# First tokens loaded by batch, a shorter warm-up, and a last norm shared with GpSimd

### What is the reference?

```python
def _layernorm(x, eps=1e-05):
    m, v = jnp.mean(x, -1, keepdims=True), jnp.var(x, -1, keepdims=True)
    return (x - m) / jnp.sqrt(v + eps)

# 1: causal attention, 16 heads of 128
q, k, v = (jnp.einsum('bsd,hed->bhse', x, W) for W in (W_Q, W_K, W_V))
scores = jnp.where(causal, -1e9, jnp.einsum('bhse,bhme->bhsm', q, k) / sqrt(128))
z = jnp.einsum('bhsm,bhme->bhse', softmax(scores), v)
x = _layernorm(x + jnp.einsum('bhse,hde->bsd', z, W_O))

# 2: a learned adjacency of 256 x 256 per batch, from ctx (4, 256, 64)
sim = mean over heads of (ctx @ Wq.T) (ctx @ Wk.T).T / sqrt(16)
A = sigmoid(sim) * (sim >= its row's 76th largest)
x = _layernorm(x + (1 - g) * x + g * (A + A.T) / 2)

# 3: 32 experts of width 96, gated, with routing weights `combine` from a top-8 router
for wgu, wd, cw in experts:
    g, u = split(x @ wgu.T)
    y += (silu(g) * u) @ wd.T * cw[:, None]
x = _layernorm(x + y)
```

### Which lines change?

The first half's tokens come in four loads of 256 columns (batch 0, then batch 1, two halves of the width each) with a semaphore for each, and are copied and subtracted in four pieces in that order. The first head fill is made in two groups of 256 columns; the other fills keep 512. Four warm-up matmuls are left of five. In every slot the exponential of the second 256 score columns goes ahead of that of the first 128 and waits for its own mask alone. Of the last norm of batch 2, ScalarE makes tile 4 and GpSimd makes tile 5 after its own two tiles; the store of a batch waits for both. Three top-k steps move from slot 56 to slot 57.

```diff
-TOPK_OF_SLOT.update({35: 0, 36: 3, 42: 0, 43: 0, 45: 2, 46: 2})
+TOPK_OF_SLOT.update({56: 0, 57: 3, 35: 0, 36: 3, 42: 0, 43: 0, 45: 2, 46: 2})
...
             def load_xt(c):
-                wait(sp, xt_lo_done, KC * c)
-                for d in range(KC):
-                    sp.dma_start(xt_raw[:, d, :], x_t[:, d, c * BLK:(c + 1) * BLK]).then_inc(in_xt[d], 16)
+
+                wait(sp, xt_lo_done, HB * KC * c)
+                for at, n in ((0, SEQ), (SEQ, SEQ)) if c == 0 else ((0, BLK),):
+                    for d in range(KC):
+                        sp.dma_start(xt_raw[:, d, at:at + n], x_t[:, d, c * BLK + at:c * BLK + at + n]).then_inc(in_xt[KC * (at // SEQ) + d], 16)
...
-            sp.wait_ge(in_xt[0], 16)
+            sp.wait_ge(in_xt[KC], 16)
             load_piece("v", 0)
-            sp.wait_ge(in_xt[1], 16)
+            sp.wait_ge(in_xt[KC + 1], 16)
...
             for b in (1, 0, 2):
-                sp.wait_ge(y_done[b], 1)
+                sp.wait_ge(y_done[b], 1 if b == 1 else 2)
...
-            for t in (0, 1):
-                ins = pool.tensor_scalar(xs[:, t, :], xs[:, t, :], mv[:, t, 0:1], rstd[:, t:t + 1], ALU.subtract, ALU.mult)
-            ins.then_inc(y_done[0], 1)
+            for t in (0, 1, 5):
+                if t == 5:
+                    pool.wait_ge(rstd_done[2], 2)
+                pool.tensor_scalar(xs[:, t, :], xs[:, t, :], mv[:, t, 0:1], rstd[:, t:t + 1], ALU.subtract, ALU.mult).then_inc(y_done[t // 2], 1)
...
             def exponent(n):
-                act.wait_ge(masked, 2 * n + 2)
                 wait(act, norm_done, 2 * n)
-                for j, part in enumerate((slice(0, P), slice(P, 3 * P))):
+                for j, part in ((1, slice(P, 3 * P)), (0, slice(0, P))):
+                    act.wait_ge(masked, 2 * n + (2, 1)[j])
                     act.activation(probs[:, part], s_neg[:, part], ACT.Exp, bias=row_min[:, j:j + 1], scale=-1.0,
                                    accum_out=row_sum[:, j:j + 1]).then_inc(exp_done, 1)
...
-            for d in range(KC):
-                tokens_hi(0, d)
+            for b in FIRST:
+                for d in range(KC):
+                    first_tokens_hi(b, d)
...
-                for t in (2 * b, 2 * b + 1):
+                for t in (2 * b, 2 * b + 1)[:2 if b in FIRST else 1]:
                     ins = act.activation(xs[:, t, :], xs[:, t, :], ACT.Identity, bias=shift[:, t:t + 1], scale=rstd[:, t:t + 1])
...
-            for d in range(KC):
-                tokens_lo(0, d)
+            for b in FIRST:
+                for d in range(KC):
+                    dve.wait_ge(xt_hi_done, KC * b + d + 1)
+                    part = slice(b * SEQ, (b + 1) * SEQ)
+                    minus_hi(xt_lo[:, d, part], xt_raw[:, d, part], xt_hi[:, d, part]).then_inc(xt_lo_done, 1)
...
-                    s, part = "qk".index(what[0]), slice(c * BLK, (c + 1) * BLK)
-                    for d in range(KC):
-                        pe.wait_ge(xt_lo_done, KC * c + d + 1)
-                        ins = three(bank, (hi[:, s, d, :], lo[:, s, d, :]), (xt_hi[:, d, part], xt_lo[:, d, part]), d == 0, d == KC - 1)
+                    s, size = "qk".index(what[0]), SEQ if f == HEAD_FILLS[0] else BLK
+                    for at in range(c * BLK, (c + 1) * BLK, size):
+                        part, to = slice(at, at + size), slice(at - c * BLK, at - c * BLK + size)
+                        for d in range(KC):
+                            pe.wait_ge(xt_lo_done, KC * (at // SEQ) + d + 1 if size == SEQ else HB * KC + (d + 1) * c)
+                            ins = three(bank[:, to], (hi[:, s, d, :], lo[:, s, d, :]), (xt_hi[:, d, part], xt_lo[:, d, part]),
+                                        to.start == 0 and d == 0, to.stop == BLK and d == KC - 1)
...
-            for n in range(5):
+            for n in range(4):
                 pe.matmul(bank_f[0][:, 0:2 * P], ident[:], mask[:], start=True, stop=True)
```

More of the change, by code:

```diff
@@ L312, in program @@
         in_x, in_ctx, in_wctx, in_gam, in_gate, in_sim = sem_each("in_x in_ctx in_wctx in_gam in_gate in_sim")
-        (in_xt,) = sem_each("in_xt", KC)
+        (in_xt,) = sem_each("in_xt", HB * KC)
         PIECES = "abvop"
@@ L756, in piece_hi, with first_tokens_hi @@
                 act.activation(hi_of[k], raw_of[k], ACT.Copy).then_inc(w_hi_done[k], 1)
+            def first_tokens_hi(b, d):
+                act.wait_ge(in_xt[KC * b + d], 16)
+                part = slice(b * SEQ, (b + 1) * SEQ)
+                act.activation(xt_hi[:, d, part], xt_raw[:, d, part], ACT.Copy).then_inc(xt_hi_done, 1)
             def tokens_hi(c, d):
-                act.wait_ge(in_xt[d], 16 * (c + 1))
+                act.wait_ge(in_xt[d], 32)
                 act.activation(xt_hi[:, d, c * BLK:(c + 1) * BLK], xt_raw[:, d, :], ACT.Copy).then_inc(xt_hi_done, 1)
@@ L976, in tokens_lo @@
             def tokens_lo(c, d):
-                dve.wait_ge(xt_hi_done, KC * c + d + 1)
+                dve.wait_ge(xt_hi_done, HB * KC + d + 1)
                 part = slice(c * BLK, (c + 1) * BLK)
```

### What did one profiled run look like?

The page is one execution under the profiler, slowest core; times in us unless marked ns, Lnnn a source line. Parts: engine busy times, 40 slices in busy tenths (PEclk is TensorE's granted clock), DMA queues, the critical chain, the costliest instruction groups (busy, mean ns, idle before and its releaser), DMA issues.

```text
span 518.1 us, 10381 instructions
## 1 busy us (share of the span) xinstructions
PE 507.3 (98%) x3372; PEld 457.0 (88%) x3372; DVE 354.8 (68%) x1025; ACT 308.4 (60%) x746; POOL 340.7 (66%) x396
## 2 busy tenths in 40 slices
PE   8999999999999999999999999999999999999995
PEld 6899899999999999999988988888788888888894
DVE  2678878889888887888896548564534444444466
ACT  5887778778777777786767554673223333322234
POOL 6866768778677887766769555988736464633324
PEclk9999999999999999999999999999999999999998
DMA  7742121133222211221210152342053333112012
GB/s 216 220 137 61 33 84 53 52 92 102 75 68 65 72 41 54 74 60 52 63 32 11 33 197 90 111 135 83 6 178 118 120 95 121 62 62 62 30 52 84
DMA packets 27382, 43.47 MB, mean 84 GB/s; under 512 B 4160, under 2 KB 11968, under 8 KB 27328
## 3 DMA queue, kind: packets, MB, share of 16 engines
q1 hardware_dynamic: 27328, 42.79, 27.4%
HBM read 41.60 MB, written 1.18 MB: 83 GB/s over the span
## 4 chain that ended last, share of the span: by engine, by line
PE 79%; POOL 8%; DVE 7%; issue 3%; ACT 2%; ACTq 0%; POOLq 0%; DVEq 0%
PE bank_f L1271 11%; PE bank_f L1273 11%; PE bank_f L1272 11%; PE bank_s L1271 5%; PE bank_a L1271 5%; PE bank_a L1273 5%; PE bank_a L1272 5%; PE bank_s L1273 4%; PE bank_s L1272 4%; PE bank_t L1405 3%; PE bank_z L1273 3%; PE bank_z L1272 3%; PE bank_z L1271 2%; PE bank_s L1392 2%; POOL wf_lo L580 2%
## 5 line engine op out<-in xcount | busy, mean ns | idle before, releaser
L730 POOL TENSOR_TENSOR silu_c<-silu_g,cw 128x512 f32<-128x512 f32 (+1 forms) x52 | 64.6, 1243 | 83.3 <-ACT silu_g L927 48.8
L974 DVE TENSOR_TENSOR h_lo<-h_sb,h_hi 128x512 fp32r<-128x512 f32 (+1 forms) x52 | 57.0, 1095 | 70.0 <-ACT h_hi L935 69.9
L596 POOL TENSOR_SCALAR probs_n<-probs,inv_sum,zero 128x128 f32<-128x128 f32 (+1 forms) x128 | 63.9, 509 | 54.0 <-DVE inv_sum L1013 52.5
L807 ACT ACTIVATE probs<-s_neg,row_min 128x128 f32<-128x128 f32 (+1 forms) x128 | 57.0, 447 | 43.9 <-DVE row_min L1007 43.9
L974 DVE TENSOR_TENSOR qk<-bank_f,qk 128x512 fp32r<-128x512 f32 x64 | 44.1, 690 | 12.4 <-ACT qk L776 12.4
L580 POOL TENSOR_TENSOR wf_lo<-wf_raw,wf_hi 128x768 fp32r<-128x768 f32 x24 | 47.9, 1995 | 1.3 <-DVE xs L1079 1.0
L776 ACT ACTIVATE qk<-bank_f 128x512 fp32r<-128x512 f32 x64 | 37.5, 586 | 18.8 <-PE bank_f L1273 18.6
L927 ACT ACTIVATE silu_g<-bank_s 128x512 f32<-128x512 f32 (+1 forms) x26 | 14.6, 563 | 52.3 <-PE bank_s L1273 52.3
L927 ACT ACTIVATE silu_g<-bank_f 128x512 f32<-128x512 f32 (+1 forms) x26 | 14.6, 563 | 47.9 <-PE bank_f L1273 47.9
L580 POOL TENSOR_TENSOR v_lo<-v_raw,v_hi 128x512 fp32r<-128x512 f32 x32 | 42.3, 1321 | 1.0 <-ACT v_hi L788 1.0
L935 ACT ACTIVATE h_hi<-h_sb 128x512 fp32r<-128x512 f32 (+1 forms) x52 | 30.8, 593 | 17.7 <-DVE h_sb L1224 17.7
(11 more groups left out here) (239 smaller groups left out, 1872.7 us busy)
## 6 DMA issues: line engine op xcount, KB each, us to landing
wf_raw<-w_ffn SPq DMA_DIRECT2D x24, 384.0 KB, 3.9
cw<-combine_dram SPq DMA_DIRECT2D x29, 192.0 KB, 2.9
raw_b<-w_qk SPq DMA_DIRECT2D x16, 256.0 KB, 2.8
raw_v<-w_v SPq DMA_DIRECT2D x16, 256.0 KB, 2.6
raw_o<-w_o SPq DMA_DIRECT2D x32, 128.0 KB, 2.2
raw_a<-w_qk SPq DMA_DIRECT2D x15, 256.0 KB, 2.6
cw<-combine_dram SPq DMA_DIRECT2D x30, 128.0 KB, 2.9
cw<-combine_dram SPq DMA_DIRECT2D x33, 64.0 KB, 2.6
```

The lines of the kernel that those rows point to most:

```text
L596: pool.tensor_scalar(dst[:, part], probs[:, part], inv_sum[:, j:j + 1], zero[:, 0:1], ALU.mult, ALU.add).then_inc(norm_done, 1)
L730: pool.tensor_tensor(silu_c[n % 2][:, part], silu_g[n % 2][:, part], cw[n % CW_BUFS][:, part], ALU.mult).then_inc(silu_c_done, 1)
L807: act.activation(probs[:, part], s_neg[:, part], ACT.Exp, bias=row_min[:, j:j + 1], scale=-1.0, accum_out=row_sum[:, j:j + 1]).then_inc(ex ...
L974: return dve.tensor_tensor(dst, src, hi.bitcast(F32), ALU.subtract)
```

### What were the times without the change?

| | us |
|---|---|
| median of 3 runs | 520.05 |
| lowest and highest run | 519.73, 520.60 |
| the profiled execution's own time | 519.89 |
| its span in the profile | 518.1 |
| matrix engine (PE) busy | 507.3 (98%) |
| VectorE (DVE) busy | 354.8 (68%) |
| ScalarE (ACT) busy | 308.4 (60%) |
| GpSimd (POOL) busy | 340.7 (66%) |

### What was expected?

The prediction took the matrix engine, busy 98% of the span, to bound the kernel, leaving gains only at head and end: 520.05 - 0.5 (head) - 0.05 (end) = 519.5 us, range 518.9 to 520.2.

### Did it help?

New time over old: 0.9965, so close to no change.

The kernel after takes 518.34 us (median of 9 runs, 518.08 to 519.34), the kernel before 520.36 us in the same comparison (9 runs, 519.64 to 520.61). The ratio is 0.9965, with a 95% interval of 0.9956 to 0.9973: 1.8 us faster by the ratio (the two medians lie 2.0 us apart), of which the prediction had 0.5. The profiled executions differ by 1.5 us of span.

A forecast was written before the change was run, and what follows sets the result against it.

The forecast's parts named there:

- The reordered exponentials and the moved top-k step: 0: Middle of the kernel: a shorter softmax chain has almost nothing to fill, so both changes gain 0 us.
- never short of work for long: From about 15 us on: the matrix engine is busy 98% of the span, so a shorter softmax chain fills almost nothing.
- The head: First microseconds: one warm-up matmul less frees 0.8 us, first fill starts near 5.5, and 0.5 us of it is kept.
- the warm-up held the first fill: Head: first low token parts are ready at 5.94 us, but warm-ups run to about 6.3, so the fill starts at 6.30.
- The strongest way to the other side: Head: tokens come late, the matrix engine idles, first fills run at slow rate, losing about 1.5 us: 521.2; slower by over 0.2%: 0.07.
- whatever the fills do: Head: the context lands at 10.80 us regardless of the fills, and the third fill's copy stands behind it.
- The end: Last five microseconds: GpSimd takes one tile of the last norm, ending near 514.75 against ScalarE's 514.83; gain 0 to 0.1 us.
- GpSimd's third tile takes 1.22 us as argued: Last norm: GpSimd needs 1.22 us for one tile and can't start before the reciprocal, done at 513.51 us.

### Why was the prediction wrong?

The main cause of the measured gain is the line that moves three top-k steps from slot 56 to slot 57. Alone it took the kernel before from 520.01 to 519.05 us (ratio 0.9981, 0.9972 to 0.999), and without it the whole change is left at 519.4 us (ratio 0.999, 0.9981 to 0.9999).

**"The reordered exponentials and the moved top-k step: 0" is the step that failed.** The two together measured 0.98 us. The reason given was that the matrix engine is busy 98% of the span and never short of work for long, so that a shorter softmax chain has nothing to fill. Averaged over 500 us that holds, and for the exponentials it nearly held: from slot 4 to slot 56 nothing changed (236.94 and 236.92 us), from slot 56 to slot 63 they are worth 0.1 us, and reordered alone they gave a ratio of 0.9995 (0.9986 to 1.0004). For the top-k steps in slot 56 it didn't hold. There VectorE does routing work for the experts besides the softmax, and its queue runs in order: two top-k steps of 0.86 us kept the reciprocal of the softmax sums from 269.58 to 270.44, though the sums were ready at 269.16. GpSimd scaled the probabilities at 270.70 instead of 269.44 us, 1.0 us late besides the 0.27 us by which the whole trace of after was already ahead, and it had no slack to make it up: a weight split and five routing steps followed without a pause, so that the next head's probabilities were late by as much (275.72 against 274.44). The matrix engine waited three times and slots 56 to 63 took 32.88 us; with the steps moved and nothing else, 31.85, and after the whole change 31.90. In slot 57 the moved steps fall into 1.05 us in which VectorE had waited for ScalarE's sums, and cost nothing. The Trainium skill's page "TensorE: Matmul & The Clock Gate" (section "Architectural detail: the array is 16× 32×32, not 1× 128×128") states that VectorE's queue is strictly first in, first out; the trace agrees, with the reciprocal behind the two steps at 270.44.

**The waits stood in the trace of before and look smaller than they were.** The list of waits of the matrix engine over these slots:

```profile
PE bank_t L1405 <- POOL probs_n L596: 0.3, 2, 0.2
PE bank_a L1271 <- DVE z_lo L974: 0.2, 1, 0.2
```

That is 0.5 us in all, and moving the steps alone made these slots 1.03 us shorter. A wait is counted from the modelled end of the matmul before it, and that lies about 0.17 us behind the moment at which the next could have started: 271.40 to 271.96 is 0.56 us where 0.23 is usual, a loss of 0.33 for a wait of 0.16. The prediction names none of these waits and doesn't ask which instruction of the diff stood ahead of them.

**The head: 0.5 us forecast, about 0.1 found, inside a scatter of 1.2.** That the warm-up held the first fill was right: with one warm-up matmul less it starts at 5.52 instead of 6.37 us. The gain isn't kept, for two reasons. First, the early matmuls run at half rate: in the trace of after 256 columns take 0.21 us from start to start, then 0.115, which is about 1.2 and 2.2 columns per ns, the engine's levels of 1.2 and 2.4 GHz. (The profile's row of the granted clock reads 1.00 in both stretches; but the first record of the clock in this trace stands at 7.45 us, at the change, and time without a record is counted as full.) The engine had been busy with warm-ups since 2.30 in every trace, and the rate rose at about 6.7, 8.3, 5.8, 6.3 and 5.2 us in five executions with five warm-ups and at 7.4, 6.8 and 6.5 us in three with four. The same page of the Trainium skill (section "What's actually happening") says that the warm-up is a matter of time and not of a number of matmuls, and that it differs from run to run; both agree with these numbers. So work that is moved ahead of the rise gains only half: with the head alone changed, whose rate rose at about the same time as that of before (6.5 and 6.7 us), the first fill started 0.85 us earlier and the second 0.44 us. In the trace of after, where the rate rose later, the first fill took 2.47 us (5.52 to 7.99) against 1.73 before (6.37 to 8.10). The strongest way to the other side that the prediction named was that the matrix engine idles for tokens and then runs the first fills at its slow opening rate, 521.2 us (its own figures, 519.5 and 1.5, add up to 521.0). The slow rate was real, but no idle time went with it. Second, the context, which the prediction took to land at 10.80 whatever the fills do, was copied at 11.30, 11.29, 11.64 and 11.85 us in the four kernels with the new loads, and at 10.77 to 11.05 in the four without, although it was issued earlier (5.59 us against 6.02). Among the four with the new loads the score of slot 4 follows this copy: 27.93 and 27.87 us with the two early ones, 28.30 and 28.32 with the two late ones. With the head alone changed, the gain of 0.44 us at the second fill had become a loss of 0.38 us at the first value fill. Why the smaller loads land the context later was not isolated; four loads take 1.84 us of the queue's time to issue instead of 0.89, so that the weights' loads behind them are issued 0.95 us later (3.04 instead of 2.09), nearer to the context's, which would fit but is not shown.

Until the score matmul of slot 4, some 28 us into the kernel, the four kernels with the old loads needed 27.74 to 28.94 us (mean 28.20), the four with the new ones 27.87 to 28.32 (mean 28.11). A fifth warm-up put back into the kernel after gave 518.61 us against 518.34, with intervals that overlap (0.9962 to 0.998 and 0.9956 to 0.9973).

**The end: 0 to 0.1 us forecast, 0 found.** GpSimd's third tile takes 1.22 us as argued, but it starts 0.10 us after the reciprocal's end and not right at it, and so ends just as far behind it as ScalarE's second tile did; the last stores start 1.90 us after the reciprocal instead of 1.89.

**A gain that nobody forecast: 0.3 us near 370 us.** In before, a VectorE product starts 0.56 us after its predecessor's end and 0.44 us after its last operand, GpSimd's, is ready (369.32); in after it is 0.20 and 0.09 us, and the matrix engine is 0.3 us earlier from there on. Cutting two VectorE subtractions into four at the start of the kernel before, and nothing else, does the same (0.20 us, and 213.07 instead of 213.38 us to the last matmul). So it hangs on the two added VectorE instructions and not on the loads or the warm-up. The long gap goes together with a load of instructions: in the three traces that have it, the DMA queue for instructions moves an 8 KB packet 0.66 to 0.71 us behind the start of the late product, and in the five that don't, the nearest packet comes 3.4 to 3.7 us ahead of the product. That the load is what holds VectorE fits all eight traces, but no run moved it on purpose, so it is not shown.

Sum by the traces: 0.98 (slots 56 to 63, of which 0.8 to 0.9 by the top-k steps and 0.1 to 0.2 by the exponentials) + 0.30 (near 370 us) + 0.25 (head, by this one execution) = 1.53 us, against 1.5 us of span and 1.8 us (1.4 to 2.3) by the runs.

### What carries over to other kernels?

Where a queue runs in order, look at what stands ahead of the one instruction that other engines wait for, slot by slot: an engine that is busy 98% of the span still lost 1.0 us to 0.86 us of background work in one slot, and a full engine further down the chain passed the delay on. The same work cost nothing one slot later, in time in which its engine had waited anyway. Read a wait of the matrix engine by the distance from start to start, and not by the bracket (0.33 us against 0.16). A gain in the first microseconds of one profile is no evidence where executions of the same head differ by 0.8 to 1.2 us.

### What did the hardware show beyond expectation?

- The moment at which the matrix engine reaches its full rate lay between 5.2 and 8.3 us in eight executions whose first matmul started at 2.30 us, and did not follow the number of warm-ups. Kernels with the loads and warm-ups of before began the score of slot 4 at 27.74, 27.93, 28.18 and 28.94 us.
- Up to that moment the traces hold no record of the clock, and the profile's figure counts such time as full speed; the distance from start to start (0.21 us for 256 columns, then 0.115) tells the level.
- Two more VectorE instructions at 5 us moved a VectorE instruction at 369 us 0.36 us closer to its predecessor; a packet of the queue for instructions, 0.7 us behind that instruction before, moved away with it.
